# The last attention layer with transposed exponentials made from score rows

## The chip, the cores and the metric

The kernel runs on one core of one Trainium2 chip. The metric is device time in microseconds, the median of the runs. The engines are TensorE (PE, with its weight loads as PEld), VectorE (DVE), ScalarE (ACT) and GpSimd (POOL); SP issues transfers.

## The reference

Four graph layers run over 8 samples of 1024 nodes with 64 features, each followed by an addition of its input and a layer norm. Only the last one is touched:

```python
Wh = jnp.einsum('bnf,of->bno', h, W)
e1 = Wh @ a[:F_OUT]
e2 = Wh @ a[F_OUT:]
e = jax.nn.leaky_relu(e1[:, :, None] + e2[:, None, :], negative_slope=ALPHA)   # ALPHA = 0.2
att = jnp.where(adj[None, :, :] > 0, e, NEG)
att = jax.nn.softmax(att, axis=-1)
h_prime = jnp.einsum('bij,bjo->bio', att, Wh)
return jax.nn.elu(h_prime)
```

## The kernel before

X holds the activations of all samples, 128 nodes on the partitions, 8 tiles of nodes (NT), 8 samples (B), 64 features (D). The three layers ahead take some 2,880 us and stay as they are. layer_norm runs between layers and loads the next layer's weights at its start (SP's loop over pairs, L134). layer3 then makes two matrices A from W and a, and l3_attention works sample by sample.

For one sample, prepare_x turns X[:, :, b, :] with 8 transposes into Tb, 64 features on the partitions. prepare_e makes a row of scores e2, the same on all partitions, in one of two psT, and with 8 one-column matmuls the column e1. prepare_v makes the values Wh in psV, which copy_v puts into Hb beside a column of ones (R = 65 columns). All small products share psV, so each waits for the reader of the one before.

Then each tile t of 128 query nodes (on the partitions, with the 1024 key nodes along the row) goes round the engines: mask (DVE, L2576) adds the mask to 0.2 of the score row and takes the row's maximum; rise (ACT, L2509) makes relu of 0.8 of the scores into up; join (POOL, L2358) adds up; bias (DVE) makes the negated maximum; exps (ACT, L2515); transpose (PE, L2416) turns the tile with eight 128x128 transposes into psE[0] and psE[1]; the two evict (ACT L2526, DVE L2599) copy these into ET, with keys on the partitions. attend (PE, L2431) multiplies Hb with ET for half of the queries, 512 columns, over the 8 key tiles, into the single psA of 65 rows; it is written out in four quarters of two key tiles, each placed behind the transposes of a tile of the next half. copy_o (DVE, L2561) empties psA, turn (PE, L2438) puts 128 queries back on the partitions, normalise divides, exp_o and finish make the elu, add_x (POOL, L2363) adds to X.

The order on each engine is written out by hand in unit, called by phases: mask runs 5 tiles ahead, rise 3, join 2, exps 1, and in tiles 1 to 3 of a sample TensorE prepares the sample after the next. Nothing is reordered by a planner. Every wait holds up all that stands behind it on its engine.

The fp32 matmul of 512 columns shows as two passes in the trace, so a pair of matmuls is "x4" there; transposes show as one pass each.

Of the kernel before, what the change touches and what calls it, by code (L numbers as in the profile page):

```python
# [14 lines left out]
F32 = mybir.dt.float32  # L15
# [7 lines left out]
P = 128  # L23
# [2261 lines left out]

def l3_attention(nc, c, X, W3T, A):

    AHEAD = 5  # L2290
    SLOPE = 0.2
    R = D + 1
    with ExitStack() as ctx:
        m = Mem(nc, ctx, "add_")
        neg, ident = c["neg"], c["ident"]
        Xb = [m.sb(f"Xb{q}", [P, NT, D]) for q in range(2)]
        Tb = [m.sb(f"Tb{q}", [D, N]) for q in range(2)]
        Hb = [m.sb(f"Hb{q}", [P, NT, R]) for q in range(2)]
        Z = m.sb("Z2", [P, NT, N])
        up = m.sb("up2", [P, 2, N])  # L2300
        mx = m.sb("mx2", [P, NT])
        na = m.sb("na2", [P, 4])
        nb = m.sb("nb2", [P, NT])
        ri = m.sb("ri2", [P, 4])
        e1 = [m.sb(f"e1{q}", [P, NT]) for q in range(2)]
        ET = [m.sb(f"ET{h}", [P, NT, HALF]) for h in range(2)]
        OT = m.sb("OT2", [R, HALF])
        o = m.sb("o2", [P, NT, D])
        oe = m.sb("o2e", [P, NT, D])
        o2 = m.sb("o2b", [P, NT, D])  # L2310
        psS = [m.ps(f"psT{i}", [P, N]) for i in range(2)]
        psE = [m.ps(f"psU{i}", [P, HALF]) for i in range(2)]
        psA = m.ps("psO", [R, HALF])
# [3 lines left out]
            "ones", "t_ps", "t", "v_ps", "v", "e1_ps", "e1", "e2_ps", "masked", "na", "bias", "relu",  # L2317
            "joined", "exps", "transposed", "ev0", "ev1", "o_ps", "ot", "on_ps", "rinv", "o1", "o2", "oexp", "o3", "x")}
        staged = [m.sem(f"at_staged{q}") for q in range(2)]

        def phases(eng, unit):

            unit(0, 0, first=True)
            with eng.Fori(0, B // 2 - 2) as i:
                unit(2 * i + 1, 1)
                unit(2 * i + 2, 0)
            unit(B - 3, 1)
            unit(B - 2, 0, ending=True)
            unit(B - 1, 1, ending=True, last=True)

        def later(b, q, t, ahead, last=False):

            t = t + ahead
            return (b, q, t) if t < NT else None if last else (b + 1, 1 - q, t - NT)

        with nc.Block() as block:

            @block.sync
            def _(sp):
                def stage(b, q):  # L2340
                    sp.dma_start(Xb[q][:, :, :], X[:, :, bass.ds(b, 1), :].squeeze(2)).then_inc(staged[q], 16)

                def unit(b, q, first=False, ending=False, last=False):
                    if not ending:
                        sp.wait_ge(S["t_ps"], 2 * b + 2)
                        apart(sp, c)
                        stage(b + 2, q)

                stage(0, 0)
                stage(1, 1)  # L2350
                phases(sp, unit)

            @block.gpsimd
            def _(pool):
                def join(b, q, t):
                    g = NT * b + t
                    pool.wait_ge(S["relu"], g + 1)
                    pool.tensor_tensor(out=Z[:, t, :], in0=Z[:, t, :], in1=up[:, t % 2, :], op=ALU.add)\  # L2358
                        .then_inc(S["joined"], 1)

                def add_x(b):
                    pool.wait_ge(S["o3"], b + 1)
                    pool.tensor_tensor(out=X[:, :, b, :], in0=X[:, :, b, :], in1=o2[:, :, :], op=ALU.add)\  # L2363
                        .then_inc(S["x"], 1)

                def unit(b, q, first=False, ending=False, last=False):
                    for t in range(NT):
                        tile = later(b, q, t, 2, last)
                        if tile:
                            join(*tile)  # L2370
                    if not first:
                        add_x(b - 1)

                pool.sem_inc(S["x"], FREE)
                for q in range(2):
                    pool.memset(Hb[q][:, :, D:R], 1.0).then_inc(S["ones"], 1)
                join(0, 0, 0)
                join(0, 0, 1)
                phases(pool, unit)
                add_x(B - 1)  # L2380

            @block.tensor
            def _(pe):
                def prepare_x(b, q, half):
                    if half == 0:
                        pe.wait_ge(staged[q], 8 * (b - q) + 16)
                    else:
                        pe.wait_ge(S["t"], 2 * b + 1)
                    apart(pe, c)
                    for t in range(4):  # L2390
                        last = pe.transpose(psV[0:D, cols(t)], Xb[q][:, 4 * half + t, :], ident[:, :])
                    last.then_inc(S["t_ps"], 1)

                def prepare_e(b, q):
                    pe.wait_ge(S["t"], 2 * b + 2)
                    for hf in range(2):
                        last = pe.matmul(psS[q][:, cols(hf, HALF)], A[1][:, :], Tb[q][:, cols(hf, HALF)],
                                         start=True, stop=True)
                    last.then_inc(S["e2_ps"], 1)
                    for t in range(NT):  # L2400
                        last = pe.matmul(psV[:, t:t + 1], Tb[q][:, cols(t)], A[0][:, 0:1], start=True, stop=True)
                    last.then_inc(S["e1_ps"], 1)

                def prepare_v(b, q):
                    for t in range(NT):
                        last = pe.matmul(psV[:, cols(t, D)], Tb[q][:, cols(t)], W3T[:, :], start=True, stop=True)
                    last.then_inc(S["v_ps"], 1)

                def transpose(b, t, first=False):
                    g = NT * b + t  # L2410
                    pe.wait_ge(S["exps"], g + 1)
                    for k in range(2):
                        if not (first and t == 0):
                            pe.wait_ge(S[f"ev{k}"], g)
                        for j in range(4):
                            end = pe.transpose(psE[k][:, cols(j)], Z[:, t, cols(4 * k + j)], ident[:, :])  # L2416
                        end.then_inc(S["transposed"], 1)

                def attend(b, q, half, quarter, early=False):

                    if quarter == 0:
                        if half:
                            for k in range(2):
                                pe.wait_ge(S[f"ev{k}"], NT * (b + 1))
                        else:
                            for k in range(2):
                                pe.wait_ge(S[f"ev{k}"], NT * b + 4)
                        if not early:
                            pe.wait_ge(S["ot"], 2 * b + half)
# [335 lines left out]
```

## Time and profile before

| | us |
|---|---|
| median of three runs | 3199.35 (3198.45 to 3200.43) |
| the profiled execution, its own time | 3198.18 |
| its span | 3196.4 |
| norm ahead of the last layer | 2857.2 to 2875.9 |
| attention of the last layer, first transfer to last addition | 2880.11 to 3172.76 |
| last norm and store | 3173.7 to 3196.4 |

Over the span PE is busy for 82%, DVE 78%, ACT 74%, POOL 63%, but these shares mix stages that work differently; the last layer has to be read by itself. Four views serve for that. The view of busy time per stretch gives, for a stretch from one time to another, its length, the busy time of PE, PEld, DVE, ACT and POOL with the number of instructions in brackets, the granted TensorE clock as a share of full speed, the busy share of the DMA engines and GB/s. The timeline gives start, duration, engine, line, operation, output and inputs, and in square brackets how long the engine had been idle and what ended that. The groups by line give total busy time and mean nanoseconds of one, then the idle time ahead. A matmul's end is modelled; from one start to the next is the surer measure of it.

### The profile page before, as it was taken

What the parts mean: (1) busy time and instruction counts of PE and PEld (TensorE: products, weight loads), DVE (VectorE), ACT (ScalarE), POOL (GpSimd) and SP (SyncE); (2) the same over time, 40 slices, a digit from 0 to 9 for tenths busy, and PEclk for the clock granted to TensorE, in tenths of its full rate; (3) what the DMA queues carried; (4) which work ended last, traced back from release to release, by engine and by line L of the source; (5) the groups of instructions that cost most, each with busy time, mean ns of one, the idle gap of its engine ahead of it and who ended that gap; (6) DMA issues with size and microseconds to landing.
All of it is one profiled execution on the core that took longest, in us unless ns stands there. A gap on an engine that the chain in (4) does not pass through costs nothing. (4 is left out here: it accounts for less than half of the span.)

```text
span 3196.4 us, 57315 instructions
## 1 busy us (share of the span) xinstructions
PE 2631.5 (82%) x14724; PEld 1344.0 (42%) x14724; DVE 2492.3 (78%) x4244; ACT 2350.3 (74%) x2995; POOL 2025.7 (63%) x1092
## 2 busy tenths in 40 slices
PE   7856666666659999999999999999996985967985
PEld 4411111111335555555555555555554553535552
DVE  5689999999677888888888888888876996344666
ACT  1578888888468888888888888888884773224674
POOL 2389999999647777777777777777770001013665
PEclk9989999999869999999999999999998997986998
DMA  6178788777239999999999999999990000000000
GB/s 193 44 201 210 208 210 207 209 210 210 70 58 180 184 183 183 183 184 183 183 182 184 183 183 183 184 182 183 182 183 14 1 0 29 1 1 17 11 0 27
DMA packets 1147079, 433.26 MB, mean 136 GB/s; under 512 B 1106305, under 2 KB 1109505, under 8 KB 1145985
## 3 DMA queue, kind: packets, MB, share of 16 engines
q1 hardware_dynamic: 1147008, 432.39, 63.9%
q8 instruction: 36, 0.59, 0.1%
q14 instruction: 35, 0.28, 0.0%
HBM read 153.30 MB, written 6.29 MB: 50 GB/s over the span
## 5 line engine op out<-in xcount | busy, mean ns | idle before, releaser
L1364 POOL TENSOR_TENSOR Ln<-Z,Hn 128x1024 f16<-128x1024 f32 x512 | 1093.4, 2135 | 352.6 <-ACT Hn L1524 351.7
L1573 DVE CUSTOM_DVE_ANT_0 Z<-psS,neg 128x1024 f32<-128x1024 f32 x512 | 625.4, 1221 | 179.1 <-PE psS L1409 157.2
L1514 ACT ACTIVATE Z<-Z,nb,TS 128x1024 f32<-128x1024 f32 x512 | 630.7, 1232 | 128.7 <-DVE nb L1583 127.3
L845 POOL TENSOR_TENSOR X<-elu,cc 128x1024 f32<-128x1024 f32 x256 | 602.2, 2373 | 50.3 <-DVE elu L905 26.1
L1524 ACT ACTIVATE Hn<-Z 128x1024 f16<-128x1024 f32 x512 | 541.2, 1057 | 56.2 <-ACT Z L1514 42.9
L1409 PE MATMUL psS<-XT,GT 128*128 (+1 forms) x2048 | 529.4, 381 | 4.6 <-DVE mx L1573 1.6
L1425 PE MATMUL psAtt<-EH,XP 128*128 128x512 f16 x1024 | 391.1, 382 | 64.2 <-DMA EL<-Ln 62.0
L1426 PE MATMUL psAtt<-EL,XP 128*128 128x512 f16 x1024 | 390.3, 381 | 0.0
L926 ACT ACTIVATE elu<-v,aggP 128x1024 f32<-128x1024 f32 x256 | 294.0, 1149 | 77.9 <-DVE v L897 74.1
L860 PE MATMUL psB<-BS,SEL 128*128 (+1 forms) x512 | 162.2, 400 | 220.3 <-DVE v L897 212.6
L897 DVE SCALAR_TENSOR_TENSOR v<-hT,aggP,psB 128x1024 f32<-128x1024 f32 x256 | 325.5, 1272 | 13.0 <-PE psB L860 12.5
L905 DVE SCALAR_TENSOR_TENSOR elu<-psXe,elu 128x1024 f32<-128x1024 f32 x256 | 312.9, 1222 | 26.3 <-ACT psXe L931 20.0
L869 PE MATMUL psA<-X,SUM 128*64 128x512 f32 x1024 | 285.6, 638 | 2.5 <-POOL X L845 2.5
L931 ACT ACTIVATE psXe<-v,aggP 128x1024 f32<-128x1024 f32 x256 | 281.6, 1100 | 0.0
L1409 PEld LDWEIGHTS psS<-XT,GT 128*128 128x128 f16 x2048 | 190.6, 100 | 179.1 <-issue 12.1
L860 PEld LDWEIGHTS psB<-BS,SEL 128*128 (+1 forms) x512 | 31.3, 98 | 451.8 <-issue 364.0
L1425 PEld LDWEIGHTS psAtt<-EH,XP 128*128 (+1 forms) x1024 | 100.2, 98 | 273.4 <-issue 168.6
L2358 POOL TENSOR_TENSOR add_Z<-add_Z,add_up 128x1024 f32<-128x1024 f32 x64 | 150.8, 2362 | 97.7 <-ACT add_up L2509 97.5
L1453 PE MATMUL psY<-TW,OT 128*128 128x64 f32 x1024 | 198.2, 275 | 9.0 <-ACT yr L1535 8.1
L1454 PE MATMUL psY<-TW,yr 128*128 128x64 f32 x1024 | 199.0, 276 | 0.0
L1453 PEld LDWEIGHTS psY<-TW,OT 128*128 128x128 f32 x1024 | 159.9, 192 | 47.7 <-ACT yr L1535 40.8
L1454 PEld LDWEIGHTS psY<-TW,yr 128*128 128x128 f32 x1024 | 156.5, 193 | 0.0
(324 smaller groups left out, 4507.6 us busy)
## 6 DMA issues: line engine op xcount, KB each, us to landing
cc<-coef_rows SPq DMA_DIRECT2D x512, 256.0 KB, 4.1
EH<-Hn SPq DMA_TRANSPOSE x512, 3.3
EL<-Ln SPq DMA_TRANSPOSE x512, 3.3
adjT<-in_adjT SPq DMA_DIRECT2D x4, 1024.0 KB, 12.2
adjn<-in_adj SPq DMA_DIRECT2D x8, 512.0 KB, 5.8
X<-in_x SPq DMA_DIRECT2D x2, 2048.0 KB, 9.6
gP<-in_xT SPq DMA_DIRECT2D x8, 256.0 KB, 5.4
adjT<-adjH SPq DMA_DIRECT2D x1, 2048.0 KB
```

The costliest lines, as they stand in the source:

```text
L845: pool.tensor_tensor(out=y[:, k, :], in0=el[:, k, :], in1=cc[:, k, :], op=ALU.mult)\
L897: dve.scalar_tensor_tensor(out=v[:, k % RING, :], in0=st["hT"][:, b, :], scalar=st["aggP"][:, b, bass.ds(j, 1)], in1=psB[:, :], op0=ALU.su ...
L905: dve.scalar_tensor_tensor(out=el[:, k, :], in0=psX[k % 2][:, :], scalar=-1.0, in1=el[:, k, :], op0=ALU.add, op1=ALU.min).then_inc(S["elu" ...
L1364: pool.tensor_tensor(out=Ln[:, r, :], in0=Z[:, r, :], in1=Hn[:, r, :], op=ALU.subtract)\
L1409: last = pe.matmul(psS[t % 2][:, cols(hf, HALF)], GT[q][:, cols(t)], xt[:, b, cols(hf, HALF)], start=start, stop=not start)
L1425: pe.matmul(psA[:, :], XP[:, j, b, :], EH[half][:, j, :], start=(j == 0), stop=False)
L1426: last = pe.matmul(psA[:, :], XP[:, j, b, :], EL[half][:, j, :], start=False, stop=(j == NT - 1))
L1453: pe.matmul(psY[:, cols(t, D)], OT[:, cols(t)], TW[q][:, WLIN:WLIN + D], start=True, stop=False)
L1454: last = pe.matmul(psY[:, cols(t, D)], yr[:, cols(t)], TW[q][:, WOUT:WOUT + D], start=False, stop=True)
L1514: act.activation(Z[:, r, :], Z[:, r, :], ACT.Exp, bias=nb[:, r:r + 1], scale=TS[q][:, 0:1], accum_out=rs[q][:, t:t + 1]).then_inc(S["exps" ...
L1524: act.activation(Hn[:, r, :], Z[:, r, :], ACT.Copy).then_inc(S["hi"], 1)
L1573: dve.tensor_tensor_reduce(out=Z[:, r, :], in0=psS[t % 2][:, :], in1=neg[:, t, :], scale=1.0, scalar=LOWEST, op0=ALU.add, op1=ALU.max, acc ...
```

## The change

The tile is made transposed from the beginning, keys on the partitions and queries along the row, so the transposes and their evictions go. With the query's own 0.2 e1 left out (it cancels in the softmax), leaky_relu(e1 + e2) is e2 + max(0.8 e1, -0.8 e2): e1 is a row, e2 a column. maxima (DVE) still makes the query tile's masked maximum, but its output goes to dump and only the maximum is kept; rise (ACT) is now one column, r. spread (POOL) adds both to cn and writes its negative into a diagonal matrix dg; row_c (PE) sums dg's partitions with a matrix of ones, which gives minus the maximum as a row in psS, copy_c (ACT) moves it to cB, and row_e1 then writes 0.8 e1 over it in psS. mask (POOL) subtracts posT, a transposed mask in bfloat16 made once from adjT, into one of three NM. join (DVE) takes the maximum of psS with the column -0.8 e2 and adds NM, into ET, and exps (ACT) works in place there.

Nodes of the lower and upper half of a sample lie in the lower and upper 64 partitions of Tb, 512 columns wide: turn_x needs 4 transposes, values and columns use block-diagonal weights WD and AD, and the row products use 64 partitions at a time. copy_o moves to ACT and adds a small constant, tiny. elu is made of two parts that POOL adds to X one after the other. The samples are unrolled. The diff shows added lines; what is removed stands in the kernel above. maxima and rise run LEAD = 14 tiles ahead of join, mask 2; preparation runs three samples ahead.

```diff
+    o = {"W3T": m.sb("W3T", [P, D]), "W3": m.sb("W3", [D, P]), "a3": m.sb("a3", [D, 2]), "adjT": m.sb("adjT3", [P, NT, N], F16)}
+    pairs = [(o["a3"][:, :], w["a3"])]
+    for h in range(2):
+        pairs += [(o["W3T"][D * h:D * h + D, :], w["W3T"]), (o["W3"][:, D * h:D * h + D], w["W3"])]
+    return o, pairs + [(o["adjT"][:, :, :], w["adjT16"].rearrange("p (t n) -> p t n", n=N))]
...
+                    for k, (col, factor) in enumerate(((0, 0.8), (1, 1.0), (1, -0.8))):
+                        dve.tensor_scalar(out=a3b[:, k, :], in0=a3b[:, k, :], scalar1=a3[:, col:col + 1], scalar2=factor,
+                                          op0=ALU.mult, op1=ALU.mult).then_inc(rep, 1)
...
+                for b in range(B):
+                    if b >= 2:
+                        sp.wait_ge(S["t_ps"], b - 1)
+                    for h in range(2):
+                        sp.dma_start(Xb[b % 2][:, :, h, :], X[:, cols(h, Q), b, :]).then_inc(staged[b % 2], 16)
...
+                def spread(b):
+                    q = b % 2
+                    pool.wait_ge(S["r"], NT * b + NT)
+                    pool.wait_ge(S["masked"], NT * b + NT)
+                    pool.tensor_tensor(out=cn[q][:, :], in0=mx[q][:, :], in1=r[q][:, :], op=ALU.add).then_inc(S["cn"], 1)
+                    pool.wait_ge(S["cn"], b + 1)
+                    if b:
+                        pool.wait_ge(S["c_ps"], b)
+                    pool.tensor_tensor(out=dg[:, :, :], in0=nI[:, :].unsqueeze(1).broadcast_to([P, NT, D]),
+                                       in1=cn[q][:, :].unsqueeze(2).broadcast_to([P, NT, D]), op=ALU.mult)\
+                        .then_inc(S["dg"], 1)
...
+                def mask(b, t):
+                    k = NT * b + t
+                    pool.wait_ge(S["cB"], b + 1)
+                    if b == 0:
+                        pool.wait_ge(S["posT"], t + 1)
+                    if k >= 3:
+                        pool.wait_ge(S["z"], k - 2)
+                    pool.tensor_tensor(out=NM[k % 3][:, :], in0=cB[b % 2][:, :], in1=posT[:, t, :], op=ALU.subtract)\
+                        .then_inc(S["nm"], 1)
...
                     for t in range(NT):
...
+                        nb, nt = (b, t + 2) if t + 2 < NT else (b + 1, t + 2 - NT)
+                        if nb < B:
+                            mask(nb, nt)
+                        if t == 1 and b + 1 < B:
+                            spread(b + 1)
+                        if t == 1 and b >= 2:
+                            add_relu(b - 2)
+                        if t == 2 and b >= 2:
+                            add_exp(b - 2)
+                for b in (B - 2, B - 1):
+                    add_relu(b)
+                    add_exp(b)
...
+                def turn_x(b):
...
+                    for t in range(Q):
+                        last = pe.transpose(psV[:, cols(t)], Xb[b % 2][:, t, :, :].rearrange("p h f -> p (h f)"), ident[:, :])
+                    last.then_inc(S["t_ps"], 1)
+
+                def columns(b):
+                    pe.wait_ge(S["t"], b + 1)
+                    for t in range(Q):
+                        pe.matmul(psV[:, cols(t, 6)], Tb[b % 3][:, cols(t)], AD[:, :], start=True, stop=True)
+                    pe.matmul(psV[0:D, 64:65], W3T[:, :], sx[b % 2][:, 0:1], start=True, stop=True).then_inc(S["ecol_ps"], 1)
+
+                def values(b):
+                    if b >= 2:
...
+                    for t in range(Q):
+                        last = pe.matmul(psV[:, cols(t)], Tb[b % 3][:, cols(t)], WD[:, :], start=True, stop=True)
+                    last.then_inc(S["v_ps"], 1)
+
+                def row_e2(b):
+                    pe.wait_ge(S["t"], b + 1)
+                    if b:
+                        pe.wait_ge(S["masked"], NT * b)
+                    for h in range(2):
+                        last = pe.matmul(psM[:, cols(h, HALF)], A[rows(h), 1, :], Tb[b % 3][rows(h), :], start=True, stop=True)
+                    last.then_inc(S["e2_ps"], 1)
...
+                def row_c(b):
+                    pe.wait_ge(S["dg"], b + 1)
+                    if b >= 2:
+                        pe.wait_ge(S["z"], NT * (b - 1))
+                    for h in range(2):
+                        last = pe.matmul(psS[b % 2][:, cols(h, HALF)], ones[rows(h), :],
+                                         dg[rows(h), :, :].rearrange("p t n -> p (t n)"), start=True, stop=True)
+                    last.then_inc(S["c_ps"], 1)
...
+                def row_e1(b):
+                    pe.wait_ge(S["cB"], b + 1)
+                    for h in range(2):
+                        last = pe.matmul(psS[b % 2][:, cols(h, HALF)], A[rows(h), 0, :], Tb[b % 3][rows(h), :],
                                          start=True, stop=True)
...
+                        pe.wait_ge(S["v"], b + 1)
+                        if 2 * b + half:
                             pe.wait_ge(S["ot"], 2 * b + half)
+                    pe.wait_ge(S["exps"], NT * b + 2 * quarter + 2)
...
+                for b in range(3):
+                    turn_x(b)
+                    if b == 0:
+                        row_e2(0)
+                    columns(b)
+                values(0)
+                row_e2(1)
+                row_c(0)
+                row_e1(0)
...
+                        if t == 1 and b + 2 < B:
+                            row_e2(b + 2)
+                        if b and t <= 4:
+                            attend(b - 1, int(t > 0), (t + 3) % 4)
+                        if b < B and t >= 5:
+                            attend(b, 0, t - 5)
+                        if t == 2 and b:
+                            turn(b - 1, 0)
+                        if t == 3 and b + 1 < B:
+                            row_c(b + 1)
+                        if t == 4 and b + 1 < B:
+                            values(b + 1)
+                        if t == 5 and b:
+                            turn(b - 1, 1)
+                        if t == 6 and b + 1 < B:
+                            row_e1(b + 1)
+                        if t == 6 and b + 3 < B:
+                            turn_x(b + 3)
+                        if t == 7 and b + 3 < B:
+                            columns(b + 3)
...
+                def rise(b, t):
+                    act.wait_ge(S["masked"], NT * b + t + 1)
+                    if t == 0:
+                        act.wait_ge(S["ecol"], b + 1)
+                    act.activation(r[b % 2][:, t:t + 1], mx[b % 2][:, t:t + 1], ACT.Relu, bias=ecol[b % 4][:, t, 0:1],
+                                   scale=(1.0 - SLOPE) / SLOPE).then_inc(S["r"], 1)
...
+                def copy_c(b):
+                    act.wait_ge(S["c_ps"], b + 1)
+                    if b >= 2:
+                        act.wait_ge(S["nm"], NT * (b - 1))
+                    act.activation(cB[b % 2][:, :].rearrange("p (t h n) -> p h t n", h=2, n=D),
+                                   psS[b % 2][:, :].rearrange("p (h t n) -> p h t n", h=2, n=D), ACT.Copy).then_inc(S["cB"], 1)
+
+                def exps(b, t):
+                    act.wait_ge(S["z"], NT * b + t + 1)
+                    act.activation(ET[b % 2][:, :, t, :], ET[b % 2][:, :, t, :], ACT.Exp, bias=ecol[b % 4][:, t, 1:2])\
+                        .then_inc(S["exps"], 1)
+
...
+                    act.activation(OT[i % 2][:, :], psA[:, :], ACT.Identity, bias=tiny[b % 4][:, 0:1]).then_inc(S["ot"], 1)
...
+                for b in range(3):
+                    copy_t(b)
+                    copy_columns(b)
+                copy_v(0)
+                act.wait_ge(S["big"], 5)
+                for t in range(NT):
+                    act.activation(posT[:, t, :], adjT[:, t, :], ACT.Relu, bias=big[:, 0:1], scale=-K).then_inc(S["posT"], 1)
+                for t in range(NT):
+                    rise(0, t)
+                copy_c(0)
+                for t in range(LEAD - NT):
+                    rise(1, t)
+                for b in range(B + 1):
...
+                        if b < B:
+                            exps(b, t)
+                        k = NT * b + t + LEAD
+                        if k < NT * B:
+                            rise(k // NT, k % NT)
+                        if t == 1 and b:
+                            copy_o(b - 1, 0)
+                        if t == 4 and b + 1 < B:
+                            copy_c(b + 1)
+                        if t == 5 and b:
+                            copy_o(b - 1, 1)
+                        if t == 5 and b + 1 < B:
+                            copy_v(b + 1)
+                        if t == 7 and b + 3 < B:
+                            copy_t(b + 3)
+                        if t == 7 and b:
+                            elu(b - 1)
+                        if t == 0 and b and b + 2 < B:
+                            copy_columns(b + 2)
...
+                def maxima(b, t):
+                    k = NT * b + t
                     if t == 0:
                         dve.wait_ge(S["e2_ps"], b + 1)
-                    if not early:
-                        dve.wait_ge(S["transposed"], 2 * g - 14)
+                        if b >= 2:
+                            dve.wait_ge(S["cn"], b - 1)
+                    if k >= 2:
+                        dve.wait_ge(S["masked"], k - 1)
...
+                    dve.tensor_tensor_reduce(out=dump[k % 2][:, :], in0=psM[:, :], in1=neg[:, t, :], scale=SLOPE,
+                                             scalar=LOWEST, op0=ALU.add, op1=ALU.max, accum_out=mx[b % 2][:, t:t + 1])\
+                        .then_inc(S["masked"], 1)
...
+                    dve.wait_ge(S["nm"], NT * b + t + 1)
+                    dve.scalar_tensor_tensor(out=ET[b % 2][:, :, t, :],
+                                             in0=psS[b % 2][:, :].rearrange("p (h n) -> p h n", h=2),
+                                             scalar=ecol[b % 4][:, t, 2:3],
+                                             in1=NM[(NT * b + t) % 3][:, :].rearrange("p (h n) -> p h n", h=2),
+                                             op0=ALU.max, op1=ALU.add).then_inc(S["z"], 1)
...
+                for k in range(LEAD):
+                    maxima(k // NT, k % NT)
+                for b in range(B + 1):
...
+                        if b < B:
+                            join(b, t)
+                        k = NT * b + t + LEAD
+                        if k < NT * B:
+                            maxima(k // NT, k % NT)
+                        if t == 3 and b:
+                            normalise(b - 1, 0)
+                        if t == 6 and b:
+                            normalise(b - 1, 1)
+                        if t == 0 and b >= 2:
+                            less_one(b - 2)
+                less_one(B - 1)
```

On PE, a sample in the middle, tiles 2 and 3 of the last sample but two, before (psU is psE, psT the score row, psO is psA):

```order
L2391 MATMUL add_psV<-ident,add_Xb 64x128 x4
L2416 MATMUL add_psU<-ident,add_Z 128x128 x8
L2431 MATMUL add_psO<-add_ET,add_Hb 65x512 x2
L2397 MATMUL add_psT<-add_Tb,A 128x512 x2
L2401 MATMUL add_psV<-A,add_Tb 128x1 x8
```

The same place now, from the score row of the sample after the next (psM):

```order
L2453 MATMUL add_psM<-add_Tb,A 128x512 x2
L2479 MATMUL add_psA<-add_ET,add_Hb 65x512 x4
L2493 MATMUL add_psV<-ident,add_OT 128x65 x4
L2479 MATMUL add_psA<-add_ET,add_Hb 65x512 x2
L2461 MATMUL add_psS<-add_dg,add_ones 128x512 x2
```

The transposes of add_Z are gone from between the matmuls of attend, and row products of 512 columns and the turn stand there.

On POOL, the last samples, before (add_Z is Z, add_up is up, add_o2b is the elu):

```order
L2358 TENSOR_TENSOR add_Z<-add_Z,add_up 128x1024 x8
L2363 TENSOR_TENSOR X<-X,add_o2b 128x8x64
L2358 TENSOR_TENSOR add_Z<-add_Z,add_up 128x1024 x8
L2363 TENSOR_TENSOR X<-X,add_o2b 128x8x64
L2358 TENSOR_TENSOR add_Z<-add_Z,add_up 128x1024 x6
```

A sample in the middle now (add_NM is NM, add_po and add_oe the two parts of the elu):

```order
L2370 TENSOR_TENSOR add_cn<-add_mx,add_r 128x8
L2374 TENSOR_TENSOR add_dg<-add_nI,add_cn 128x512
L2390 TENSOR_TENSOR X<-X,add_po 128x8x64
L2385 TENSOR_TENSOR add_NM<-add_cB,add_posT 128x1024
L2396 TENSOR_TENSOR X<-X,add_oe 128x8x64
L2385 TENSOR_TENSOR add_NM<-add_cB,add_posT 128x1024 x7
```

Eight operations of 1024 columns stay; spread's two and a second addition into X stand among them.

## Rows read from the trace of the kernel before

**Rows 1.** Busy time per stretch: preparation, a steady sample, the sample after it.

```profile
2880.11:2905.25 25.14, 18.10 (x56) 11.77 (x56) 3.06 (x7) 0.00 (x0) 0.15 (x2) 0.50 0.19 42
3014.12:3045.16 31.04, 28.50 (x148) 16.98 (x148) 20.27 (x40) 21.85 (x27) 20.07 (x9) 1.00 0.04 8
3045.16:3077.96 32.80, 30.20 (x148) 17.36 (x148) 20.39 (x40) 21.94 (x27) 20.06 (x9) 0.95 0.00 0
```

**Rows 2.** Timeline at the layer's end: second-half matmuls, last addition into X.

```profile
3159.59 7.05 PE L2431 MATMUL add_psO<-add_ET,add_Hb 128*65 128x512 f32 x16 [1.08 <-DVE add_OT L2561]
...
3171.50 1.26 POOL L2363 TENSOR_TENSOR X<-X,add_o2b 128x512 f32<-128x512 f32 x1 [11.31 <-DVE add_o2b L2618]
```

**Rows 3.** Timeline of one tile's beat on ScalarE.

```profile
3144.65 1.14 ACT L2515 ACTIVATE add_Z<-add_Z,add_nb 128x1024 f32<-128x1024 f32 x1
...
3145.70 1.14 ACT L2509 ACTIVATE add_up<-add_Z,add_e 128x1024 f32<-128x1024 f32 x1
...
3146.73 0.58 ACT L2526 ACTIVATE add_ET<-add_psU 128x512 f32<-128x512 f32 x1
...
3147.21 1.14 ACT L2515 ACTIVATE add_Z<-add_Z,add_nb 128x1024 f32<-128x1024 f32 x1
```

**Rows 4.** Timeline of a steady sample: TensorE's preparation and a wait behind it.

```profile
3090.19 1.98 PE L2397 MATMUL add_psT<-add_Tb,A 64*128 64x512 f32 x4
...
3092.01 1.84 PE L2401 MATMUL add_psV<-A,add_Tb 64*128 64x1 f32 x16
...
3094.48 0.60 ACT L2526 ACTIVATE add_ET<-add_psU 128x512 f32<-128x512 f32 x1 [2.96 <-PE add_psU L2416]
...
3099.11 2.00 PE L2406 MATMUL add_psV<-W3T,add_Tb 64*128 64x64 f32 x16
```

**Rows 5.** Timeline at clock 1.00: a weighted-sum pair, then a turn.

```profile
2950.85 1.93 PE L2431 MATMUL add_psO<-add_ET,add_Hb 128*65 128x512 f32 x4
2952.62 0.41 PE L2438 MATMUL add_psV<-ident,add_OT 65*128 65x65 f32 x4
```

**Rows 6.** Timeline of the preparation: first transposes, first score row, first exp.

```profile
2883.32 1.03 PE L2391 MATMUL add_psV<-ident,add_Xb 128*64 128x128 f32 x4 [4.41 <-DMA add_Xb<-X]
...
2887.03 3.78 PE L2397 MATMUL add_psT<-add_Tb,A 64*128 64x512 f32 x4 [0.78 <-DVE add_Tb L2555]
...
2915.70 2.19 ACT L2515 ACTIVATE add_Z<-add_Z,add_nb 128x1024 f32<-128x1024 f32 x2
```

**Rows 7.** Groups by line, whole span, shapes kept apart: prices of single operations.

```profile
L1364 POOL TENSOR_TENSOR Ln<-Z,Hn 128x1024 f16<-128x1024 f32 x512 | 1093.4, 2135 | 352.6 <-ACT Hn L1524 351.7
...
L897 DVE SCALAR_TENSOR_TENSOR v<-hT,aggP,psB 128x1024 f32<-128x1024 f32 x256 | 325.5, 1272 | 13.0 <-PE psB L860 12.5 <-issue 0.2
...
L2358 POOL TENSOR_TENSOR add_Z<-add_Z,add_up 128x1024 f32<-128x1024 f32 x64 | 150.8, 2362 | 97.7 <-ACT add_up L2509 97.5
...
L2576 DVE CUSTOM_DVE_ANT_0 add_Z<-add_psT,neg 128x1024 f32<-128x1024 f32 x64 | 77.3, 1212 | 0.0
...
L2363 POOL TENSOR_TENSOR X<-X,add_o2b 128x512 f32<-128x512 f32 x4 | 5.1, 1269 | 23.5 <-DVE add_o2b L2618 23.5
...
L434 ACT ACTIVATE small<-small 64x1 f32<-64x1 f32 x16 | 3.2, 201 | 0.4
```

**Rows 8.** Timeline of the norm ahead of the last layer: first load, last step.

```profile
2857.18 0.48 SPq L134 DMA_DIRECT2D W3T<-in_W3T  x1
...
2874.35 1.55 POOL L195 TENSOR_TENSOR X<-X,var 128x512 f32<-128x512 f32 x1 [1.00 <-DVE var L168]
```

**Rows 9.** Busy time per stretch while layer 2's load of adjT runs.

```profile
2678.00:2682.00 4.00, 0.00 (x0) 0.00 (x0) 3.08 (x7) 0.21 (x1) 2.54 (x2) 0.50 0.85 360
```

**Rows 10.** Busy time per stretch: TensorE's clock, twice last layer, once layer 0.

```profile
2962.46:2966.05 3.59, 3.59 (x21) 2.61 (x20) 1.83 (x3) 1.78 (x2) 3.40 (x2) 1.00 0.00 0
2966.30:2969.60 3.30, 3.30 (x11) 1.90 (x10) 1.86 (x4) 2.67 (x3) 0.36 (x1) 0.52 0.00 0
300.00:320.00 20.00, 13.41 (x52) 2.71 (x52) 19.65 (x17) 17.77 (x17) 19.42 (x9) 1.00 0.88 214
```

More of the change, by code:

```diff
@@ L2316, in l3_attention, with rows, up_to @@
         S = {k: m.sem("at_" + k) for k in (
-            "ones", "t_ps", "t", "v_ps", "v", "e1_ps", "e1", "e2_ps", "masked", "na", "bias", "relu",
-            "joined", "exps", "transposed", "ev0", "ev1", "o_ps", "ot", "on_ps", "rinv", "o1", "o2", "oexp", "o3", "x")}
+            "set", "nI", "big", "posT", "t_ps", "t", "ecol_ps", "ecol", "tiny", "v_ps", "v", "e2_ps", "masked", "r", "cn", "dg",
+            "c_ps", "cB", "e1_ps", "nm", "z", "exps", "o_ps", "ot", "on_ps", "rinv", "o1", "oexp", "orelu", "o2", "x1", "x2")}
         staged = [m.sem(f"at_staged{q}") for q in range(2)]
[L2321 to L2334, printed above, removed]
+        def rows(h):
+            return slice(D * h, D * h + D)
+        def up_to(n):
+            return min(n, B)
         with nc.Block() as block:
@@ L2366, in unit @@
-                def unit(b, q, first=False, ending=False, last=False):
-                    for t in range(NT):
[L2368 to L2377, printed above, removed]
@@ L2402, in prepare_e @@
                     last.then_inc(S["e1_ps"], 1)
[L2404 to L2417, printed above, removed]
@@ L2429, in attend @@
                             pe.wait_ge(S["ot"], 2 * b + half)
+                    pe.wait_ge(S["exps"], NT * b + 2 * quarter + 2)
                     for j in (2 * quarter, 2 * quarter + 1):
-                        last = pe.matmul(psA[:, :], Hb[q][:, j, :], ET[half][:, j, :], start=(j == 0), stop=(j == NT - 1))
+                        last = pe.matmul(psA[:, :], Hb[b % 2][:, j, :], ET[b % 2][:, half, j, :], start=(j == 0),
+                                         stop=(j == NT - 1))
                     if quarter == 3:
@@ L2529, in unit @@
-                def unit(b, q, first=False, ending=False, last=False):
-                    for t in range(NT):
-                        rising, tile = later(b, q, t, 3, last), later(b, q, t, 1, last)
-                        if tile:
-                            exps(*tile)
-                        if rising:
-                            rise(*rising)
-                        evict(b, t, first)
-                        if t == 5 and not last:
-                            copy_v(b + 1, 1 - q, first)
-                        if t == 7 and not first:
-                            exp_o(b - 1)
@@ L2551, in _ @@
             @block.vector
             def _(dve):
-                def copy_t(b, q, half):
-                    dve.wait_ge(S["t_ps"], 2 * b + half + 1)
-                    dve.tensor_copy(Tb[q][:, cols(half, HALF)], psV[0:D, :]).then_inc(S["t"], 1)
-                def copy_o(i, early=False):
-                    dve.wait_ge(S["o_ps"], i + 1)
-                    if not early:
-                        dve.wait_ge(S["on_ps"], i)
-                    dve.tensor_copy(OT[:, :], psA[:, :]).then_inc(S["ot"], 1)
```

379 lines of the change are left out of this document (138 added, 241 removed).

## The prediction

> **What bounds the kernel now.** I first split the last layer's attention by the view of busy time per stretch. It runs from 2880.11 us to the last addition into X, which ends at 3172.76 [rows 1, 2]: 292.65 us. The first 25 us prepare two samples and mask nothing. A steady sample takes 31.04 us, with TensorE busy in 28.50 of them and every other engine under 22; one like it takes 32.80 with the granted clock at 0.95 [rows 1]. So TensorE sets the pace, and the next thing to see is why.
>
> The timeline of a quiet stretch shows the beat of one row tile: exp starts at 3144.65, rise at 3145.70, the eviction at 3146.73, the next exp at 3147.21 [rows 3]. That is 2.56 us on ScalarE, and 8 tiles make 20.5. TensorE takes as long: transposes of one tile and one pair of weighted-sum matmuls. What stretches 20.5 to 31 is TensorE's own work for the sample: score matmuls of 1.82 (3090.19 to 3092.01), 16 one-column passes of 1.84, after which ScalarE had been idle for 2.96, and the values of 2.00 [rows 4]. They come between transposes, and ACT and DVE wait for the transposes.
>
> **What goes.** All 64 transposes of a sample leave TensorE (what the beat of 2.56 leaves beside a pair of 1.77: 0.8 a tile, 6.3 a sample), the two evictions of each tile leave ScalarE (0.48 by the starts [rows 3], 3.8 a sample) and VectorE, the full-width rise leaves ScalarE (8 of 1.03 become 8 of one column), and POOL's join becomes a subtraction of posT.
>
> **What a sample costs afterwards, engine by engine, at clock 1.00.**
> TensorE: eight pairs of weighted-sum matmuls of 1.77 (2950.85 to 2952.62 [rows 5]) are 14.2. Three row products (row_e2, row_c, row_e1), each two matmuls of 512 columns from 64 rows like L2397, are 3 x 1.82 = 5.5. values has 8 passes where L2406 had 16: 1.0. columns has 10 small passes of the kind of L2401: 1.15. Four transposes in turn_x take half of their 1.03 at the low clock [rows 6]: 0.5. Two turns of 0.41 [rows 5] make 0.8. Sum 23.15, against 28.50 busy before.
> POOL: eight subtractions with a bfloat16 second input. The trace has 2.36 with all float32 and 2.14 with 16-bit second input and output [rows 7]. The output stays float32, so I take 2.36: 18.9, and keep 2.14 (17.1). spread multiplies 512 elements with both inputs broadcast: 1.27 by the 512-element addition into X [rows 7], at most the 2.36 of a subtraction; I take 1.27, the row of its size, and 0.2 for its 8-element addition. Two additions into X instead of one are 2 x 1.27. Sum 22.9, or 21.1 at the low price.
> VectorE: eight maxima of 1.21 and eight joins. A join is a scalar_tensor_tensor from PSUM and SBUF; the same operation took 1.27 in layer 0 [rows 7]. That is 9.7 + 10.2, and with about 1.6 for normalise and less_one 21.5. psM is single: after the last maximum of a sample row_e2 must run (1.82) before the next, and only one join (1.27) covers it: 0.6 more, 22.1.
> ScalarE: eight exp of 1.14 [rows 3], eight one-column rises of 0.20 [rows 7], and about 5 of copies: 16. It is out of the race.
>
> TensorE, POOL and VectorE come within 1.1 us of each other, so the bound is TensorE's 23.15 plus what the hand-overs cost. psA is single: copy_o, now on ScalarE, must empty it twice a sample before attend goes on. In the new order row_e2 (1.82) stands ahead of attend behind the first hand-over and values (1.0) behind the second, and each covers a copy of 0.6 (the eviction of the same 512 columns [rows 3]). If that cover were gone, 2 x 0.6 would be added. Behind the waiting turn, columns and row_c on TensorE's queue stand further attends, so a late ScalarE copy is paid in full. Before, 31.04 held 28.50 of TensorE work, 2.5 us of waiting. Afterwards I allow 0 to 2.5 and take 0.85, nearer the low end because of the cover: **24.0 us a sample**, 23.15 to 25.65. If the passes are closer than I read them, POOL's low price and 22.5 on TensorE are the floor. A dip of the clock as in the 32.80 sample adds 1.76: 27.4 at the top.
>
> The Trainium skill speaks against this change in one place: "GPSIMD Engine Reference", section 4.1, gives elementwise work with two inputs to VectorE, as about twice as fast there. The trace agrees on the price (2.36 against 1.21 to 1.27). By that rule the eight subtractions would stand on VectorE, which would then need about 32 us a sample; here they lie on an engine whose sum stays under TensorE's.
>
> **The start.** The first exp started at 2915.70 [rows 6]. Now it waits for a longer chain. Setup of layer 3 has four more operations and one 384-column matmul: 1.5 more. Two DMAs bring a sample where one did: 0.6. So turn_x begins at 2885.4 instead of 2883.3. TensorE is at the low clock here (0.50 [rows 1]), where a row product takes 3.78 [rows 6]. Then, one behind the other because psV is single: three samples of transposes (1.0), copy (0.8), columns (2.3) and their copies (0.4), with one row_e2, 17.4; values and copy 2.6; the eight posT, which ScalarE makes in order ahead of the rises, 8.4 at the 1.05 from start to start of rows 3; eight rises 1.6; spread 1.5; row_c 3.8; copy_c 1.1; row_e1 3.8; the first join 1.3. That ends at 2927, about 11 us after the first exp started before. The 2 MB load of adjT is queued in the norm ahead, behind five small ones, from about 2860.2; that norm ran from 2857.2 to 2875.9 [rows 8]. The same load ahead of layer 2 moved at 360 GB/s [rows 9], which makes 6 us of it. It costs nothing, with 9 us of the norm left to cover it; without that cover, 6.
>
> **The sum.** First join ends at 2927. Seven samples of 24.0 bring the first join of the last one to 3095. The first of the seven runs partly at the low clock, but has only three pairs of attend: twice 12.4 is 24.8, near the same. The last sample has no spread and no maxima: seven subtractions and two additions are 19, to 3114. Then the end: exp 1.14, pair 1.77, copy 0.7, the second half's 7.05 [rows 2], turn 0.4, copy 0.7, turn 0.4, normalise 0.6, exp and relu 1.3, two additions 2.5, hand-overs 0.6: 17.2, to 3131.2. Before it was 3172.76, so 41.6 less. Span 3196.4 - 41.6 = 3154.8. The profiled execution took 3198.18, 1.78 around its span, and the median of the runs lies 1.17 above it: **3158 us**.
>
> **Rivals.**
> 1. *Hand-overs do not overlap*, 28 us a sample. POOL's spread waits for the eighth rise, which waits for join, maximum, join, maximum (5.0) while POOL has one subtraction of 2.36 to do: 2.8 idle if POOL is not late already; row_c then queues behind attends, and copy_c holds the next mask for about 2. For it: three engines near 23 cannot all run ahead. Against it: if POOL is the late one, its rise is long done. 7 x 4.0 later: 3186.
> 2. *The clock falls*, the one that ends slower. At 2962.46 TensorE worked without a gap on 64-row products and one-column passes at 1.00, and the next stretch, 2966.30 to 2969.60, was granted 0.52, still without a gap [rows 10]. The low level is 1.2 GHz, the high one 2.4. The change adds two more 64-row products a sample and takes out all the 128-row transposes. At the low level a sample needs 46.3 on TensorE. With a share f of it low the sample is 24.0 + 23.15 f, and the whole gain of 41.6 is gone at 5.9 us a sample, f = 0.26. At f = 0.4 the time is 3158 + 65 = 3223. Against it: attend is 14.2 of the 23.15 and stands between the row products, and in layer 0 matmuls of 64 weight columns with TensorE busy 13.41 of 20 held 1.00 [rows 10].
> 3. *No gain*, 30 us a sample from both together: 3200.
> The Trainium skill ("TensorE: Matmul & The Clock Gate", HAM oscillation) makes idle gaps the cause of a throttled clock. By it the waits for psA would bring rival 2; the fall at 2966.30 came without any idle, so this trace does not bear that cause out.
>
> **How the numbers follow.** Forecast (22.5 to 27.4 a sample, start 5 either way) 0.70; better than that 0.05; rival 1 0.12; rival 3 0.05; rival 2 0.08. At 22.5 the time is 3147 and with a start shorter by 4 it is 3143; at 27.4 it is 3182, and rival 1 lies at 3186 give or take 8, so 3188 as the top takes in most of it. Outside stay about 0.18. A measurement of this kernel can tell about 0.2%, 6 us. Forecast, better and rival 1 are all beyond that: faster 0.87; rival 3 same 0.05; rival 2 slower 0.08.
>
> **What would show it.** Right: exp spaced about 3.0 us in the middle samples; a sample from one first join to the next of 23 to 26; TensorE busy over 0.9 of it at 1.00; the first exp near 2927; the addition into X that ends the layer near 3131. Wrong: POOL idle before L2370 by 2 us or more each sample (rival 1); granted clock under 0.9 in the middle samples (rival 2); a subtraction with bfloat16 well over 2.36; a join well over 1.27; the norm ahead stretched by the load.

## The result, and the profile after

The changed kernel takes 3141.15 us (3139.88 to 3143.91), against 3199.72 before: a ratio of 0.982, with a 95% interval of 0.980 to 0.984. It is faster, as forecast, by 58.6 us instead of 41 (1.8%, against 4 us between its runs), and lies 1.9 us under the low end of the range.

In the profiled execution (3140.36, span 3138.6) the layer's last addition into X ends at 3114.92, where 3131.2 was forecast. The 16.3 between them fall into three parts: the first join ends at 2920.63, not 2927 (6.4); from it to the last sample's first join are 160.6, not 168 (7.4); from there to the end 33.7, not 36.2 (2.5).

Busy time per stretch, of a sample in the middle (from one spread to the next; columns as in [rows 1]):

```profile
3016.00:3039.57 23.57, 20.57 (x76) 8.16 (x76) 21.88 (x30) 15.51 (x27) 20.47 (x13) 1.00 0.00 1
```

The sample of 31.04 [rows 1] is now 23.57. TensorE is busy in 20.57 of it, not in 23.15: 0.87, under the 0.9 that the prediction named as a sign of being right. It is no longer the busiest: VectorE is (21.88).

The groups of GpSimd and VectorE in the layer (line, operation, names, count, then busy us, mean ns, then idle time before and its releasers):

```profile
L2385 POOL TENSOR_TENSOR add_NM<-add_cB,add_posT 128x1024 f32<-128x1024 f32 x64 | 135.0, 2142 | 6.3 <-ACT add_cB L2561 3.4 <-DVE add_ET L2639 2.9
L2374 POOL TENSOR_TENSOR add_dg<-add_nI,add_cn 128x512 f32<-128x512 f32 x8 | 8.4, 1044 | 0.6
L2639 DVE SCALAR_TENSOR_TENSOR add_ET<-add_psS,add_ecol,add_NM 128x1024 f32<-128x1024 f32 x64 | 81.3, 1277 | 11.5 <-POOL add_NM L2385 10.4 <-PE add_psS L2468 1.0
```

A subtraction took 2.14, the low price, not 2.36 [rows 7]; a join 1.28, as forecast. less_one took between 0.43 and 1.98. And GpSimd idles before L2370 (spread's first operation, last line of the timeline below), the sign that the prediction gave for rival 1.

TensorE's timeline, a row product and what follows it, in the preparation and in a middle sample:

```profile
2886.34 2.08 PE L2453 MATMUL add_psM<-add_Tb,A 64*128 64x512 f32 x4 [0.78 <-ACT add_Tb L2533]
2888.35 1.87 PE L2435 MATMUL add_psV<-AD,add_Tb 128*128 128x6 f32 x8
...
3022.35 1.13 PE L2461 MATMUL add_psS<-add_dg,add_ones 64*128 64x512 f32 x4
3023.41 1.93 PE L2479 MATMUL add_psA<-add_ET,add_Hb 128*65 128x512 f32 x4
```

By the starts a row product takes 2.01 at the low clock and 1.06 at clock 1.00, where [rows 6] gave 3.78 (a duration) and [rows 4] 1.82 (by the starts) for the same number of matmuls of the same shape.

Timeline of the place where GpSimd waits: less_one, the join, the maximum and the rise behind it, then spread; and the run of seven subtractions ahead:

```profile
3021.85 14.70 POOL L2385 TENSOR_TENSOR add_NM<-add_cB,add_posT 128x1024 f32<-128x1024 f32 x7
3034.85 1.98 DVE L2660 TENSOR_SCALAR add_oe<-add_oe 128x512 f32<-128x512 f32 x1
3036.75 1.27 DVE L2639 SCALAR_TENSOR_TENSOR add_ET<-add_psS,add_ecol,add_NM 128x1024 f32<-128x1024 f32 x1
3037.95 1.21 DVE L2628 CUSTOM_DVE_ANT_0 add_dump<-add_psM,neg 128x1024 f32<-128x1024 f32 x1
3039.20 0.29 ACT L2554 ACTIVATE add_r<-add_mx,add_ecol 128x1 f32<-128x1 f32 x1
3039.57 0.20 POOL L2370 TENSOR_TENSOR add_cn<-add_mx,add_r 128x8 f32<-128x8 f32 x1 [3.02 <-ACT add_r L2554]
```

The seven subtractions end at 3036.55 and less_one at 3036.83, 0.28 later. In the sample before, a subtraction that began at 3010.85 ended at 3012.98, and less_one, begun at 3011.76, at 3013.26: 0.28 again. So VectorE's instruction is held until GpSimd's ends. Then come a join, a maximum and a rise, and GpSimd has waited 3.02, the same in each of five samples.

### The profile page after: what moved, and what is told of

It is laid out like the page before. It is cut to its first block and busy times, and to the rows that moved or that the text cites. A ratio compares the mean times of both kernels' runs of the same rounds, so it can differ in the third digit from the quotient of the medians.

```text
span 3138.6 us, 55707 instructions
## 1 busy us (share of the span) xinstructions
PE 2562.4 (82%) x14130; PEld 1266.1 (40%) x14130; DVE 2494.1 (79%) x4175; ACT 2306.8 (73%) x3003; POOL 2029.7 (65%) x1120
## 5 line engine op out<-in xcount | busy, mean ns | idle before, releaser
L1760 POOL TENSOR_TENSOR X<-X,out_o 128x256 f32 (+1 forms) x16 | 11.7, 729 | 225.3 <-DVE out_o L1968 175.9
```

## The experiments

The layer began between 2882.06 and 2887.69 in the profiled executions, by what came ahead. The table therefore counts within the layer: from the first transposes to the first join's start, a steady sample at clock 1.00 from one first join to the next, and from the first transposes to the last addition's end. Times without a spread are of one execution. The kernel before, run beside each group of these, took 3191.61 to 3201.04, so what rests on a single time a few us away is read within the layer alone.

| kernel | to first join | steady sample | layer | time |
|---|---|---|---|---|
| changed kernel | 34.88 | 23.1 to 23.6 | 230.5 | 3141.15 |
| e1_same_rows | 39.81 | 24.5 | 244.0 | 3155.05 (3151.54 to 3155.43) |
| e2_dve_extra | 34.89 | 23.8 | 234.7 | 3146.84 |
| e3_pe_extra | 34.87 | 24.7 | 237.9 | 3149.70 |
| e4_pool_extra | 34.88 | 22.5 | 228.0 | 3140.17 |
| e5_less_stt | 34.88 | 23.35 | 233.7 | 3144.65 |
| e6_no_less | 34.88 | 21.9 | 222.9 | 3133.22 (3132.28 to 3134.70) |
| e7_turn_first | 34.88 | 23.6 | 231.0 | 3141.33 |
| e8_posT_order | 26.56 | 23.1 to 23.6 | 221.3 | 3132.21 |
| e9_posT_f32 | 30.94 | 25.3 (by spread) | 241.5 | 3151.56 |
| e10_spread_later | 34.88 | 22.7 | 226.1 | 3137.65 |
| c1_three | 26.57 | 21.3 | 209.2 | 3121.31 (3116.43 to 3122.57) |
| c2_five | 26.56 | 22.0 | 210.3 | 3122.61 (3119.91 to 3124.23) |

**The row products.**

```diff
-A[rows(h), 1, :], Tb[b % 3][rows(h), :]
+A[rows(0), 1, :], Tb[b % 3][rows(0), :]
...
```

> Both matmuls of a row product (row_e2, row_c, row_e1) read partitions 0 to 63; in the changed kernel one reads 0 to 63 and the other 64 to 127. The second half of each score row and of each row of maxima is therefore computed from the first half's data; the work is equal in number and shape. Theory A (two 64-row matmuls on different halves of the partitions run side by side): a product grows from 1.06 us, start to start, to about 1.82 at clock 1.00, and from 2.0 to 3.8 at the low clock. The first join, 2919.35 in the changed kernel, comes 3 x 1.75 = 5.2 later. If VectorE sets the pace (steady sample 23.6), only row_e2's 0.76 shows in a sample, since VectorE waits for it: 24.4. Total 5.2 + 6 x 0.76 = 10 more: 3151. Theory B (TensorE sets the pace): 2.3 a sample, 3141 + 5 + 16 = 3162. Theory C (no side by side; the product is short for another reason): nothing moves, 3141.

```profile
2883.93 3.78 PE L2453 MATMUL add_psM<-add_Tb,A 64*128 64x512 f32 x4 [0.78 <-ACT add_Tb L2533]
2887.64 1.87 PE L2435 MATMUL add_psV<-AD,add_Tb 128*128 128x6 f32 x8
...
3031.10 1.98 PE L2461 MATMUL add_psS<-add_dg,add_ones 64*128 64x512 f32 x4
3033.01 1.50 PE L2479 MATMUL add_psA<-add_ET,add_Hb 128*65 128x512 f32 x3
```

Theory A holds. On the same 64 partitions a product takes 3.71 and 1.91 by the starts; on two halves, 2.01 and 1.06. The first join comes 4.9 later and a sample takes 0.9 more. The whole is 13.9 longer, somewhat more than expected.

**Who sets the pace.** One operation more a sample, on each of the three engines in turn.

> One more maximum a sample on VectorE (1.14 us start to start) in the first six samples, written to a tile that nobody reads. Theory A (VectorE's queue sets the pace): a steady sample goes from 23.6 to 24.7, in all 6 x 1.14 = 6.8 more, 3148. Theory B (TensorE, or GpSimd's own sum, sets it): 23.6 stays, 3141 to 3142.

> One pair of weighted-sum matmuls more a sample (1.77 us; two row tiles are added twice into the first half's sum). Theory A (VectorE sets the pace, TensorE has 3 us to spare): a steady sample stays at 23.6 to 24.0, 3141 to 3144. Theory B (TensorE sets it): 23.6 becomes 25.4, 8 x 1.77 = 14 more, 3155.

> One more product of the size of spread's (1.04 us) a sample on GpSimd, between two subtractions in the middle of the sample, written to a tile that nobody reads. Theory A (VectorE sets the pace): GpSimd's wait before spread shrinks from 3.02 to about 2.0 and the sample stays at 23.6, 3141. Theory B (rival 1 of the prediction, GpSimd's own 20.5 plus its wait for the eighth rise is the loop that sets it): 24.6 a sample, 7 x 1.04 = 7 more, 3148.

None fits one busy engine. VectorE's 1.14 more cost 0.3 in a steady sample (23.84 against 23.57; of the 4.3 in the layer 3.9 came in the first two samples, which have no less_one, the second of them also at a granted clock of 0.86 instead of 0.92). TensorE's 1.77 cost 1.1, though it is idle for 3: the pair stands ahead of row_e1, and VectorE then waits 1.53 for that. And 1.04 more work on GpSimd made the sample 0.6 to 1.1 *shorter*: the added product moved the subtractions against less_one, which then took 0.88, and GpSimd's wait before spread fell to 0.75:

```profile
3034.15 0.88 DVE L2667 TENSOR_SCALAR add_oe<-add_oe 128x512 f32<-128x512 f32 x1
3037.76 0.20 POOL L2371 TENSOR_TENSOR add_cn<-add_mx,add_r 128x8 f32<-128x8 f32 x1 [0.75 <-ACT add_r L2561]
```

This led to a new theory, a loop: GpSimd's 20.55 of work, its last subtraction holding less_one, and the 3.02 until spread may start; 23.57 in all. Two runs test it from two sides.

```diff
-posT = m.sb("posT", [P, NT, N], BF16)
+posT = m.sb("posT", [P, 4, N])
...
```

> posT is held in float32 instead of bfloat16, in four tiles instead of eight to fit, so that tiles 4 to 7 are masked with the rows of tiles 0 to 3; ScalarE makes four posT instead of eight (4.2 us less ahead of the first join). The price first: 2.14 becomes 2.36 if the 16-bit second input alone gives the lower price, and stays 2.14 if the output's own kind decides. Theory A (the pace is a loop: GpSimd's 20.5 of work, then 3.02 in which it waits for VectorE's less_one, held until the subtraction before ends, a join, a maximum and the eighth rise): a steady sample grows by 8 x 0.22, from 23.6 to 25.3. Theory B (VectorE's own queue sets the pace): 23.6 stays, and GpSimd's wait before spread shrinks to 1.3.

```diff
-if t == 1 and b + 1 < B:
+if t == 2 and b + 1 < B:
     spread(b + 1)
```

> On GpSimd, spread of the next sample stands one row tile later, behind the subtraction of tile 4 instead of tile 3; nothing else is changed. Theory A (the loop through GpSimd's wait of 3.02 sets the pace): the wait goes; VectorE's own work and its two waits are left, with less_one held for about half a subtraction: 22 to 22.8 a sample, 5 x 1.2 = 6 less, 3135. Theory B (VectorE's queue sets the pace, GpSimd's wait costs nothing): 23.6 stays, 3141.

Both say the loop. With float32 a subtraction takes 2.36, the sample, from one spread to the next, 25.32 to 25.37 as worked out, though three of the four had a granted clock of 0.90 to 0.93, and the wait stays 3.02:

```profile
2967.49 2.36 POOL L2385 TENSOR_TENSOR add_NM<-add_cB,add_posT 128x1024 f32<-128x1024 f32 x1
...
3041.05 0.20 POOL L2370 TENSOR_TENSOR add_cn<-add_mx,add_r 128x8 f32<-128x8 f32 x1 [3.02 <-ACT add_r L2554]
...
3066.37 0.20 POOL L2370 TENSOR_TENSOR add_cn<-add_mx,add_r 128x8 f32<-128x8 f32 x1 [3.02 <-ACT add_r L2554]
```

With spread one tile later the wait is gone, and a sample takes 22.7 (VectorE, busy for 21.4, is then the closest to it):

```profile
3014.90 0.21 POOL L2370 TENSOR_TENSOR add_cn<-add_mx,add_r 128x8 f32<-128x8 f32 x1
```

**less_one.**

> less_one (minimum with 1, minus 1, on 128x512 in SBUF) is issued as scalar_tensor_tensor with a column of -1 spread over the second input, in place of tensor_scalar with two constants. In the changed kernel it takes 1.50 to 1.98 us in the steady samples and always ends 0.28 after the end of the GpSimd subtraction running beside it, and 0.43 where GpSimd stands still. Theory A (only the form of tensor_scalar is held until GpSimd's instruction ends): the new form is not held and takes 0.6 to 0.7; a steady sample drops from 23.6 to about 22.4, and the whole by 6 x 1.2 = 7, 3134. Theory B (any VectorE instruction whose inputs both come from SBUF is held): it still ends behind the subtraction, at 1.5 to 2.2, and the total stays at 3141. The Trainium skill states the second (SBUF - State Buffer, the part on the ports of the engines: a DVE instruction in a two-port mode or with two SBUF inputs and a GpSimd one exclude each other).

Theory B holds. The other form is held too: it ran from 3036.67 for 2.22, and the subtractions beside it ended at 3038.34, 0.55 before it:

```profile
3017.83 0.20 POOL L2371 TENSOR_TENSOR add_cn<-add_mx,add_r 128x8 f32<-128x8 f32 x1 [3.29 <-ACT add_r L2555]
...
3023.65 14.69 POOL L2386 TENSOR_TENSOR add_NM<-add_cB,add_posT 128x1024 f32<-128x1024 f32 x7
...
3036.67 2.22 DVE L2662 SCALAR_TENSOR_TENSOR add_oe<-add_oe,add_m 128x512 f32<-128x512 f32 x1
```

The maxima and joins, which read one input from PSUM, keep 1.22 and 1.28 beside the same subtractions. The loop follows: held 0.27 longer, less_one makes GpSimd wait 3.29 before spread instead of 3.02, and a sample at clock 1.00 takes 23.8 from one spread to the next (23.35 from one first join to the next, in the one such stretch at 1.00) instead of 23.57. From the total, 3.5 higher, no more is read: two of its samples had a granted clock of 0.93 and 0.92.

In formulas, with the engine behind each:

```diff
-oe = Exp(o);  po = Relu(o)                      (ScalarE)
-oe = min(oe, 1) - 1                             (VectorE)
+oe = Relu(-o);  po = Relu(o);  oe = Exp(-oe)    (ScalarE)
```

> less_one leaves VectorE: ScalarE makes exp(-relu(-x)), and the -1, the same for all 64 features of a node, is left to the layer norm that follows and takes the mean away. ScalarE gets one more 512-element operation a sample (0.6). Theory A (VectorE sets the pace): 1.4 to 1.9 less a sample in samples 2 to 6 and 0.4 in the tail, 23.6 becomes 21.7 to 22.2; in all 5 x 1.8 + 0.4 = 9 less: 3132. Theory B (another engine or loop sets it at 23.5): 3140 to 3142.

7.9 less; 21.9 a sample, with GpSimd's wait down to 1.3, which with its 20.45 of work makes the sample again. Theory A named the right number for the wrong reason: e2 and e10 show that not VectorE's sum counts, but its place in the loop.

**Two orders.**

> On TensorE the second turn of a sample stands ahead of the first weighted-sum pair of the next half, not behind it. In the changed kernel VectorE waits 0.85 to 0.93 us a sample for that turn. If VectorE sets the pace: the wait goes and 23.6 becomes about 22.8; 6 x 0.8 = 5 less, 3136. If the wait returns elsewhere (the turn now waits for copy_v, and the joins queue behind normalise): 3140 to 3142.

No gain. The wait for the turn went, VectorE waited 1.4 for row_e1 instead, and GpSimd's 3.02 stayed.

> ScalarE makes the first sample's eight rises ahead of the eight posT tiles, and three of these fill its wait for row_c. In the changed kernel the eight posT (8.4 us) stand ahead of the rises, on the way to the first join at 2919.35. Theory A (they lie wholly on the path): the first join comes 6 to 7 us earlier, near 2913, and the end with it: 3134. Theory B (VectorE's 14 maxima ahead of the first join end at 2912 and its queue needs the time anyway, and the first exp waits for the posT that are left): 2 to 4 less, 3138.

Theory A holds, and more: 8.3 less to the first join, 8.9 in the whole. The eight posT had lain wholly on the path.

**Together.**

> Three edits together: less_one taken off VectorE with exp(-relu(-x)) on ScalarE and the -1 left to the layer norm behind; the first sample's rises ahead of the posT tiles; spread one row tile later. Alone the first gave 21.87 a sample with GpSimd still waiting 1.3 before spread, the second 7.8 us less up to the first join (counted from the first transposes). Together, if the loop through spread is what is left: 21.0 to 21.5 a sample, 3138.6 - 8 (start) - 6 x 2.4 (samples) = 3116 in the span, 3119 in time. If VectorE's waits for row_e2 and the turn set the pace: 21.9 a sample, 3123.

> The three edits of the version before, and on TensorE two changes of order: the second turn ahead of the weighted-sum pair of its step, and row_e1 of the next sample ahead of the pair of its step. The turn alone gained nothing while the loop through spread set the pace, and made VectorE wait 1.4 for row_e1. If in the version of three edits (21.32 a sample, 3121.3) VectorE's waits for the turn (0.85) and for row_e2 (0.35) are what is left above its own work, a sample drops to 20.6 to 20.9 and the whole by 3 to 4: 3117 to 3118. If TensorE at 20.5 or GpSimd at 20.5 take over, nothing above 0.2 a sample: 3120.

The three edits give 21.3 a sample, as expected, and 3121.31, a ratio of 0.975 (0.974 to 0.977) to the kernel before and 20 less than the changed kernel. The last two orders add nothing (3122.61, within the spread of both): a sample takes 22.0, since VectorE waits 1.9 for row_e2 where it had waited 0.35 for it and 0.86 for the turn. With three edits the layer's middle stands close to its sums:

```profile
2999.16:3020.48 21.32, 20.51 (x76) 8.13 (x75) 19.98 (x29) 15.81 (x28) 20.50 (x13) 1.00 0.00 0
```

## Why the prediction was right and wrong

**What bounded before, and what goes:** right in kind. TensorE's work fell by 7.9 a sample, and the full-width rises and evictions no longer show on ScalarE (15.5 busy).

**TensorE's sum: the step that failed first, a term of the wrong size.** "Three row products ... each two matmuls of 512 columns from 64 rows like L2397, are 3 x 1.82." The row was of two matmuls on the same 64 partitions; the change puts them on two halves, where they run side by side. This was 3 x 0.76 too much in a sample; the rest of the sum, 20.87, stands against 20.57 measured. In the start it was 4.9 by e1, of the 6.4 missed there (0.9 more is that the first transposes began at 2884.47, not 2885.4, in an execution whose norm ahead began 0.7 earlier). e1 prices the term in the whole: with the row's duration the kernel takes 3155.05, within the range. The Trainium skill states the overlap ("TensorE: Matmul & The Clock Gate", Part 3: Packing small matmuls, The mechanism): matmuls on different row groups of the array overlap. The prediction did not weigh that rule; e1 agrees with it (1.91 against 1.06).

**GpSimd's sum:** 22.9 taken, 20.55 measured. 2.36 was the wrong end of the pair: the 16-bit second input alone gives 2.14 (e9: 2.36 with float32). spread took 1.04 where 1.27 was the row.

**VectorE's sum:** maxima and joins were right; less_one was not. Of the 1.6 for normalise and less_one, normalise's two of 0.6 leave it 0.4, which the same operation took in the kernel before. There, by its timeline, GpSimd stood still at that moment, waiting for what VectorE made of it:

```profile
3012.64 0.43 DVE L2613 TENSOR_SCALAR add_o2e<-add_o2e 128x512 f32<-128x512 f32 x1 [1.06 <-ACT add_o2e L2519]
...
3014.12 1.27 POOL L2363 TENSOR_TENSOR X<-X,add_o2b 128x512 f32 x1 [2.63 <-DVE add_o2b L2618]
```

Beside a subtraction it is held. The Trainium skill ("SBUF — State Buffer", SBUF: two separate sides) states a lock between the two engines, for VectorE's two-port modes and for two SBUF inputs; both forms here were held (1.98, 2.22), so the trace agrees; whether the first form ran in such a mode no run shows.

**The period: the bound that failed.** 24.0 came out near the measured 23.1 to 23.6 by luck. The text had TensorE's 23.15 plus 0.85 of waiting; TensorE's work was 2.6 less and its waiting 3.0, more than the 2.5 allowed at most, and the two errors cancel. What set the pace was the loop of GpSimd's 20.55 and 3.02. That is rival 1's mechanism, at a smaller price: it was worked out at 28 with sums near 23, a wait of 2.8 and about 2 more for copy_c. The wait was 3.02, by way of the held less_one, one join, one maximum and the rise; the 2 for copy_c does not show; and with the true sum it gives 23.6. The sign "GpSimd idle before spread by 2 us or more" came in full while the time fell below the forecast: a wait named as a sign has to be read together with the sum that it is added to. Of the 7.4 missed over seven samples, 5.9 are the first two (20.03 and 22.09): neither has less_one, the first has no normalise, and the "24.8" for the first was TensorE's, while VectorE's beat of 2.34 a tile set it.

**The rest.** adjT's load cost nothing that shows (the norm ahead took 18.7, as before). The clock (rival 2) held 1.00 in most middle samples and 0.93 in one of 24.4, by the busy time per stretch. The tail was 2.5 shorter, in keeping with the cheaper subtractions (seven of 0.22 less); no run took that apart.

**The range** ended at 3143, with 22.5 a sample and a start 4 shorter (its chances speak of 5). The seven samples, 22.9 on the mean, stayed above that floor; the start, 6.4 shorter, and the end, 2.5 shorter where nothing was allowed, took the time below it. Nothing in the range moved the row products by what the change did to them. They and the subtractions' price are each worth 10 to 14 us in the whole (13.9 in e1; 10.4 in e9, with a start 3.9 shorter).

## What to carry to other kernels

When a price is taken from a row, compare what the two instructions read and where, not only their shape: here the partitions of a matmul, the type of one input, and what ran on the engine beside it each moved a price, by a tenth up to more than fourfold. When three engines come out within 1 us of each other, look for the loop that goes through all of them (who waits for whom, in which order on each queue) before adding waits to the largest sum; its test is an operation added where an engine seems idle, and its cure may be one line of order.

## What the runs showed of the hardware

Two 64-row matmuls on partitions 0 to 63 and 64 to 127 take 1.06 instead of 1.91 at clock 1.00, and 2.01 instead of 3.71 at the low level. A VectorE instruction with its inputs in SBUF alone, begun while a GpSimd subtraction with a bfloat16 second input runs, ends 0.28 (one tensor input) or 0.55 (two) after it, and one that reads PSUM beside SBUF is not held (1.22, 1.28). Beside float32 subtractions (e9) it was twice held for longer, 3.33 and 5.17, through two and three GpSimd operations, and ended 0.29 after the last of them; why is open. A GpSimd subtraction of 128x1024 elements from float32 into float32 takes 2.14 with a bfloat16 second input and 2.36 with float32. More work on GpSimd made the kernel's steady sample shorter, by moving the moment at which the hold ended.
